# Moving the splitting of expert weights between GpSimd, VectorE and ScalarE in an audio tower

**Profiler page.** One profiled execution on the slowest core, in us unless ns is written; L12 is line 12 of the kernel. 1 busy time (PEld: TensorE's weight loads), 2 busy tenths in 40 slices (PEclk: granted clock), 3 DMA queues, 4 the chain that ended last, 5 costly groups with the idle time before them and its releaser, 6 DMA issues. The chain is left out here.

```text
span 1676.4 us, 33167 instructions
## 1 busy us (share of the span) xinstructions
PE 1496.2 (89%) x10617; PEld 1205.5 (72%) x10617; DVE 1400.0 (84%) x2892; ACT 1169.1 (70%) x3256; POOL 725.7 (43%) x742
## 2 busy tenths in 40 slices
PE   4489999999999999999999889588999999999976
PEld 3367677667667676766676667477888998999976
DVE  5778688878888889789888854558999999999996
ACT  2247787877887888878888777665666665666652
POOL 1121042331432333233334232343777777767684
PEclk7699899989999999999999988689999999999988
DMA  4000011110111011011010010536666766766662
GB/s 127 29 29 29 11 56 38 37 54 28 45 54 38 35 54 44 29 54 44 29 58 28 23 37 27 171 124 167 156 170 168 169 153 153 169 158 171 151 164 52
DMA packets 116556, 139.70 MB, mean 83 GB/s; under 512 B 20881, under 2 KB 95362, under 8 KB 116482
## 3 DMA queue, kind: packets, MB, share of 16 engines
q1 hardware_dynamic: 87120, 107.30, 21.3%
q0 software_dynamic: 26592, 29.92, 9.3%
q10 hardware_dynamic: 2770, 1.56, 0.3%
HBM read 91.36 MB, written 42.44 MB: 80 GB/s over the span
## 5 line engine op out<-in xcount | busy, mean ns | idle before, releaser
L1536 POOL DMA_INDIRECT out<-ey,etoken x142 | 251.8, 1773 | 150.6 <-DMA out<-ey,etoken 70.5
L1260 ACT ACTIVATE probs<-ps,nmax 128x128 f32<-128x128 f32 x768 | 270.9, 404 | 28.5 <-DVE nmax L1820 28.5
L1002 PE MATMUL ps<-w_hl,h_hi 128*128 128x384 f32 x852 | 254.2, 369 | 6.4 <-DVE ey L2008 6.1
L1306 ACT ACTIVATE h_full<-ps,eb 128x512 f32<-128x512 f32 (+1 forms) x234 | 157.7, 674 | 101.1 <-PE ps L987 101.0
L1004 PE MATMUL ps<-w_hl,h_lo 128*128 128x192 f32 x852 | 216.2, 254 | 0.0
L1969 DVE TENSOR_TENSOR h_lo<-h_full,h_hi 128x512 fp32r<-128x512 f32 (+1 forms) x234 | 195.1, 894 | 5.7 <-ACT h_hi L1307 5.4
L1820 DVE TENSOR_REDUCE nmax<-ps 128x6 f32<-128x768 f32 x128 | 120.1, 950 | 91.2 <-PE ps L906 91.1
L1260 ACT ACTIVATION_READ_ACCUMULATOR probs<-ps,nmax 128x1 f32 x768 | 188.2, 245 | 0.0
L1002 PEld LDWEIGHTS ps<-w_hl,h_hi 128*128 128x128 f32 x852 | 163.8, 192 | 7.7 <-issue 6.8
L1526 POOL TENSOR_TENSOR w_lo<-w_raw,w_hi 128x1536 fp32r<-128x1536 f32 x38 | 152.7, 4019 | 37.1 <-ACT w_hi L1286 37.1
L1004 PEld LDWEIGHTS ps<-w_hl,h_lo 128*128 128x128 f32 x852 | 166.7, 196 | 0.0
(11 more groups left out here) (334 smaller groups left out, 3575.9 us busy)
## 6 DMA issues: line engine op xcount, KB each, us to landing
w_raw<-in_L_ffn_w SPq DMA_DIRECT2D x38, 576.0 KB, 4.9
ex<-expert_rows_in SPq DMA_DIRECT2D x32, 528.0 KB, 5.8
w_raw<-in_L_ffn_w SPq DMA_DIRECT2D x38, 384.0 KB, 5.3
w_raw<-in_L_ffn_w SPq DMA_DIRECT2D x76, 192.0 KB, 5.9
xt<-in_x SPq DMA_DIRECT2D x16, 768.0 KB, 4.6
hA_kept<-hA SPq DMA_DIRECT2D x16, 384.0 KB, 2.6
out<-resC SPq DMA_DIRECT2D x16, 384.0 KB, 2.5
expert_rows_in<-xt SPq DMA_DIRECT2D x9, 528.0 KB, 4.4
```

What stands on the lines that cost most here:

```text
L1002: nc.tensor.matmul(ps[:, 4 + s, 0:2 * C], h_hi[b][:, m, q], w2_hl[b][:, m, :], start=(m == 0), stop=False)
L1260: last = nc.scalar.activation(probs[:, t % 2, HJ * c + j, :], ps[:, 4 + j, c * P:(c + 1) * P], ACT.Exp, bias=nmax[:, t, j, c:c + 1], accum ...
L1306: nc.scalar.activation(h_full[:, m, 0:n], ps[:, m % 4, 0:n], ACT.Gelu, bias=eb1[u][:, m:m + 1])
L1536: nc.gpsimd.indirect_dma_start(total, bass.IndirectOffsetOnAxis(ap=etoken[u][:, s:s + 1], axis=0), ey[b][:, s, :], None, bounds_check=NB * ...
```

**Starting point.**

| | us |
|---|---|
| median of 3 runs | 1673.23 |
| lowest and highest | 1662.42, 1675.08 |
| profiled execution, own time | 1678.2 |
| its span | 1676.4 |
| PE, DVE, ACT, POOL busy in the span | 1496.2, 1400.0, 1169.1, 725.7 |

**Reference program.**

```python
probs = jax.nn.softmax((flat @ router_w.T).astype(jnp.float32), axis=-1)
top_w, top_i = jax.lax.top_k(probs, 2)
top_w = top_w / top_w.sum(-1, keepdims=True)
out = jnp.zeros_like(flat)                       # flat: 8192 x 192
for e in range(8):
    w_e = jnp.sum(top_w * (top_i == e), axis=-1)[:, None]
    h = gelu(flat @ w1[e] + b1[e])               # w1[e]: 192 x 768, exact gelu
    out = out + w_e * (h @ w2[e] + b2[e])        # w2[e]: 768 x 192
return flat + out
```

**Change tried.** From the fifth tile (number 4, `EARLY`) on, the remainder of the first weights is taken by VectorE instead of GpSimd, and the rounding of the second weights is done by ScalarE instead of VectorE; VectorE's remainder of the second weights moves behind the result of the step. SyncE asks for a tile's second weights one step later than its first.

```diff
+            def load_second(t, e):
+                b = t[1] % HB
+                if at_least(t, HB):
+                    sp.wait_ge(S["w2_split"], splits(t, -HB))
+                sp.dma_start(w2_raw[b][:, :, :],
+                             a["L1_ffn_w2"][bass.ds(e * F, F), :].rearrange("(m p) n -> p m n", p=P))\
+                    .then_inc(e_w2[b], 16)
...
             def e_step(t):                       # SyncE
                 if shift(t, 0):
                     load_rows(t)
-                    load_weights(t)
+                    load_first(t, expert(t))
+                before = shift(t, -1)
+                load_second(before, expert(before))
...
+            def e_second_high(t):                # ScalarE
+                b = t[1] % HB
+                act.wait_ge(e_w2[b], uses(t) * 16)
+                act.wait_ge(S["e_down_psum"], number(t) - HB + 1)
+                nc.scalar.activation(w2_hl[b][:, :, 0:C], w2_raw[b][:, :, :], ACT.Copy).then_inc(S["w2_high"], 1)
...
                 if shift(t, 2):
                     e_rows(shift(t, 2))
+                if shift(t, 1):
+                    e_second_high(shift(t, 1))
...
             def e_step(t):                       # GpSimd
-                if shift(t, 2):
+                if shift(t, 2) and not split_late(shift(t, 2)):
                     e_weights(shift(t, 2))
...
+            def e_first_low(t):                  # VectorE
+                b = t[1] % HB
+                dve.wait_ge(S["w_high"], splits(t))
+                dve.wait_ge(S["e_up_psum"], FM * (number(t) - HB + 1))
+                nc.vector.tensor_tensor(w1_lo[b][:, :, :], w1_raw[b][:, :, :], w1_hi[b][:, :, :].bitcast(F32),
+                                        ALU.subtract).then_inc(S["w_low"], 1)
+
+            def e_second_low(t):
+                b = t[1] % HB
+                dve.wait_ge(S["w2_high"], number(t) - EARLY + 1)
+                nc.vector.tensor_tensor(w2_hl[b][:, :, C:2 * C], w2_raw[b][:, :, :], w2_hl[b][:, :, 0:C].bitcast(F32),
+                                        ALU.subtract).then_inc(S["w2_split"], 1)
...
                 if shift(t, 2):
                     e_rows(shift(t, 2))
-                if shift(t, 1):
+                if shift(t, 2):
+                    e_first_low(shift(t, 2))
+                if shift(t, 1) and not split_late(shift(t, 1)):
                     e_weights(shift(t, 1))
                 if shift(t, 0):
                     if at_least(t, EARLY):
                         e_pick(t)
                     e_result(t)
+                if shift(t, 1) and split_late(shift(t, 1)):
+                    e_second_low(shift(t, 1))
```

More of the change, by code:

```diff
@@ L314, in build_tower @@
             b1_in b1_psum b1_ready b1_stored
-            w_high w_low w2_split e_xT_psum x_high x_low e_up_psum e_hid e_hid_low e_down_psum
+            w_high w_low w2_high w2_split e_xT_psum x_high x_low e_up_psum e_hid e_hid_low e_down_psum
             e_picked e_y e_added
@@ L427, in at_least, with split_late @@
             return not isinstance(t[0], int) or number(t) >= n
+        def split_late(t):
+            return at_least(t, EARLY)
         def last_round(i):
@@ L582, in load_biases, with load_first @@
                 biases_of(t, expert(t))
-            def load_weights(t):
+            def load_second(t, e):
[5 more added lines that the diff above has]
+                    .then_inc(e_w2[b], 16)
+            def load_first(t, e):
                 j, b = number(t), t[1] % HB
-                e = expert(t)
                 w1 = a["L1_ffn_w1"]
@@ L594, in load_weights @@
                 biases_of(t, e)
[L595 to L599, removed]
+            def load_weights(t):
+                e = expert(t)
+                load_first(t, e)
+                load_second(t, e)
             def e_step(t):
@@ L617, in _ @@
             store_h(NG - 1)
-            load_weights(early(3))
+            load_first(early(3), expert(early(3)))
             sp.wait_ge(S["pads_ready"], 1)
```

**Estimate beforehand.** It took TensorE to bound the full tiles and VectorE the half tiles: 0 to 3 us gained in the former, 7 to 11 us in the latter, 12 us with the full stretch; forecast 1661 us, between 1645 and 1677.

**Outcome.** Faster: a run takes 0.64% less time than it did.

| | before | changed |
|---|---|---|
| median of 19 runs, us | 1671.02 | 1659.55 |
| lowest and highest, us | 1657.28, 1689.25 | 1648.38, 1673.32 |
| ratio, 95% interval | | 0.9936 (0.9917 to 0.9954) |
| profiled execution, own time, us | 1678.2 | 1648.38 |

The ratio is worth 10.7 us of 1671 (7.7 to 13.9); it is taken over the fast runs of both kernels, and so is not quite the quotient of the two medians. The two profiled executions differ by 30 us, three times as much, and that must not be put down to the change: about 11 us of it lie ahead of the first expert result, where the compute engines of both kernels run the same instructions (the weighting of tile 0 starts at 1138.2 us before and 1127.3 after), and the kernel before, profiled once more, took 1671.69 us.

A forecast was written before the change was run, and what follows sets the result against it.

The forecast's parts named there:

- Net, VectorE loses near 3 us a step: VectorE, each step: some 4 us of stretching and 0.8 us of rounding leave, an estimated 1.8 us remainder comes.
- The full tiles have no hole to close: Full tiles: TensorE is busy for all of the 80 us window, so VectorE's loss gains only 0 to 3 us.
- The half tiles give 7 to 11 us: Last, half-sized tiles: seven steps of 11.5 us each, 80.7 us, shrink to 10 to 10.5 us each.
- What follows them stayed: After the seven half-tile steps: the last twenty us, a closing matmul and scatter, stay.
- The scatters should hold a step near 10 us: Half tiles: scatters, each waiting for the one before to land (67.6 us of waits), limit a step to near 10 us.
- The way to the slower side, ScalarE's new rounding holding the gelus: ScalarE: rounding delays next tile's gelus 1.1 us in 35 steps, 39 us against 12 gained: 1700 us; slower by over 1%: 0.10.

**Why the prediction was right, and where a step of it was not.**

The prediction was 1661 us, 12 us below the 1673 us known for the kernel before: 0 to 3 us of it in the full tiles and 7 to 11 us in the half tiles. The middles of these two ranges add up to 10.5, so the 12 lies in the upper part of its own sum. Measured were 1659.55 us and a ratio of 0.9936 (0.9917 to 0.9954), 10.7 us.

**Main cause.** While GpSimd subtracts for 4.0 us, an operation of VectorE beside it that reads both inputs from SBUF ends only after it; in the last, half-sized tiles VectorE has hardly a pause, so such waits lengthen its steps. Taking that one subtraction off GpSimd is the main part of the gain: done alone it gave a ratio of 0.9950 (0.9930 to 0.9970); with it put back, and everything else of the change kept, the ratio was 0.9994 (0.9971 to 1.0017). From the start of the weighting of tile 30 to that of tile 38, the end stretch, the profiles show 85.4 and 83.2 us before, 82.5 with the subtraction put back, 83.7 with the new load order alone, and 72.4, 72.3 and 72.9 where GpSimd only scatters. That the gain is GpSimd's own time, with scatters and remainders that come sooner, the traces do not bear out: in the half tiles of the kernel before VectorE waited for no scatter and TensorE for no remainder of GpSimd.

**Net, VectorE loses near 3 us a step: held as a sum, not as an account of the full tiles.** Its busy time fell from 1400.0 to 1303.9 us, 96.1 us in 35 tiles, 2.75 each. The remainder of the first weights took 1.76 us there (1.8 estimated from 1152 columns). But with the subtraction put back on GpSimd and the rest of the change kept, VectorE's busy time was lower still, 1281.7 us: in most full tiles the subtraction then fell where VectorE stood waiting, and stretched nothing. That kernel gained nothing, because in its half tiles the operations were stretched as before. What VectorE sums up to over the span does not decide the time; what it loses in the half tiles does. The Trainium skill's "SBUF — State Buffer" (Who interferes with whom) gives the reason for the stretching: a VectorE instruction with two SBUF inputs contends with a GpSimd instruction that reads SBUF, and the loser blocks fully. The traces agree: a product of four columns took 4.82 us instead of 0.16, while an addition of 768 columns, one of whose inputs lies in PSUM, kept its 0.96 us in the midst of a subtraction (1371.11 us, within 1368.29 to 1372.34, in the kernel with the subtraction put back).

**The full tiles have no hole to close: held, as far as the runs can tell.** VectorE's busy time got 73 us shorter there (373.9 to 300.7), and the 26 tiles took 376.8 us instead of 382.3 and 379.1. But with the subtraction moved in the half tiles alone, the untouched full tiles took 375.7 us: some executions of the old code lose a few us there, others none. With the subtraction put back, when most of these tiles were free of stretching, they took 378.7 us. The half-tile run's ratio, 0.9954 (0.9922 to 0.9985), is close to that of moving it in every tile. The intervals do not exclude a part of a few us in the full tiles.

**The half tiles give 7 to 11 us: held for the stretch counted.** The seven steps that took 80.7 us before took 70.6 us (from the remainders of tile 31, at 1554.77 us, to those of tile 38, at 1625.33), 10.1 us each, 10.1 less in all. The second profiles have 80.9 and 71.2. What follows them stayed, as predicted: 21.4 us before, 21.2 after.

**The scatters should hold a step near 10 us: wrong.** The prediction took the 67.6 us that scatters waited after 1200 us for the one before to land as a sign of what holds the half tiles. Nearly all of it lies in the full tiles: in the seven steps of the kernel before it is 2.6 us, in those of the changed kernel 18.4. And these waits of GpSimd did not hold the steps: from the weighting of tile 31 on they took 8.7 to 9.5 us, five in a row, and VectorE waited for a scatter once in them, for 0.8 us. VectorE is the busiest engine there, 41.2 of 45.2 us, in steps of the 9 us that the prediction gave it; ScalarE, given about 9.5 us a step, needed 7.0. That the seven steps still came to 10.1 us each is luck: the first two of them hold full-tile work and lasted 14.1 and 11.7 us, which the prediction did not price apart.

**The way to the slower side, ScalarE's new rounding holding the gelus: did not come.** The rounding took 1.26 us a tile (1.1 estimated), but ScalarE has only 47 us of work in the 72 us of the end stretch; its waits for first weights fell from 110.4 us (86.6 in the second profile) to 10.8 us. This fall, the largest among the waits, is worth little: the kernel with the subtraction put back on GpSimd has it too (11.0 us) and gains nothing.

TensorE's clock went along: over the end stretch the granted clock was 0.86 and 0.90 in the mean before, so for a part of it at the lower of its two levels (1.2 and 2.4 GHz), and 0.98 after. TensorE had stood waiting for VectorE for 15 us there (66.8 us busy of 85.4); in the changed kernel its 384-column matmuls of that stretch took 377 ns in the mean instead of 401. TensorE's busy time fell by 5.3 us there (66.8 to 61.5); how much of the shorter stretch is owed to the clock, and how much to VectorE directly, no run separates.

**What to carry to other kernels.**

When VectorE shows single operations of very different length for one shape, look at what GpSimd runs at that moment: the helper may cost more than it takes over. The Trainium skill's "Perfetto Trace Analysis" (Optimizing Scalar/DVE Operations) warns that moving work between those two might not help because of their shared port. Here, with 1.76 us a tile moved back to VectorE and nothing else changed, VectorE's busy time fell to 1334.6 us, from 1400.0 and 1392.3 in the two profiles before. Do not take busy time for the gain, though: the kernel in which VectorE was busy least, 1281.7 us, was no faster than the one before, since its half tiles were stretched as ever. Cut both traces at the same tiles before reading a difference, and profile the old kernel twice: of 30 us between two profiles 10.7 were the change.

**What the runs showed of the hardware that was not expected.**

The wait does not depend on the size of VectorE's operation: four columns took 4.82 us, a weighting of 384 took 4.67. Whether it comes at all depends on what VectorE has at hand at that moment: with the subtraction put back on GpSimd it met an idle VectorE, or an addition that reads PSUM, in most full tiles, and cost nothing. And the loser was VectorE: GpSimd's subtraction never took longer than 4.11 us in the kernel before (one took 4.48 with the subtraction put back). With the new load order alone the record even has VectorE's product of four columns begin 0.7 us ahead of the subtraction that it outlasts (1285.16 against 1285.86); spans on GpSimd are rough in such a record, so which of them comes first stays open.
